# Sandwich block on eight cores: first stage by half units, with the statistics ahead of VectorE's units

## Chip, cores and metric

One Trainium2 chip, all 8 cores, one program. Each core takes one half (2048 tokens) of one of four sequences, and all 4096 tokens of that sequence for keys and values. The metric is the device time of the slowest core, in microseconds.

## The reference, cut to what matters

```python
x = x + layernorm(attention(layernorm(x)))      # 4 x 4096 tokens, 1024 wide, 16 heads of 64
x = x + layernorm(ffn(layernorm(x)))            # routed experts, two rounds, refine layer

# attention
qkv = layernorm(x) @ qkv_w.T + qkv_b
attn = softmax(q @ k.T / 8); out = (attn @ v) @ proj_w.T + proj_b
```

Only the beginning of the attention is touched: the layer norm of the 4096 tokens and the first projections (keys and queries of head pair 0, values of head pairs 0 and 1).

## The kernel before

The kernel has three blocks one behind the other: attention, projection head, feed-forward. In each, every engine runs an order of instructions written out by hand, with semaphores between engines. The attention block has a first stage (up to 162 us in the profile) and then the loop over scores, exponentials and values, which ScalarE's exponential (L665) sets the pace of. The rest of the projections is fed into that loop.

The first stage runs over 8 chunks of 512 tokens, each of 4 token tiles of 128.

- SyncE loads each token tile (`xt`, L329 and L336) into one of 8 slots. A slot is loaded again once ScalarE has normalised what was in it (`a_xn`).
- VectorE makes the statistics of a tile (`stats`: two BATCH_NORM_STATS2 at L689 and one BATCH_NORM_AGGREGATE at L695). ScalarE makes the reciprocal deviation of four tiles together (`rstd`: L625 and L627), when all four statistics are there. VectorE makes the bias from it (`center`, L702, tile `nm`), and ScalarE normalises tile by tile (`norm`, L636, tile `xn`).
- TensorE transposes a normalised tile in eight pieces (`token_tile`, L487), and ScalarE copies it out (`turned`, L642, tile `XnT`).
- TensorE works through the units of the chunk. A K or Q unit (L513) projects 512 tokens, a V unit (L528) 256 tokens; each has 16 pieces of two matmuls. The two matmuls of a piece use 64 rows of the array each and write to two banks; pieces 0 to 7 write rows 0 to 63 into one bank and rows 64 to 127 into the other, and pieces 8 to 15 the other way round. So piece 8 waits until piece 7 has landed (`t_cr`). An NK or NQ unit (L539) sums the squares of K or Q with ones: two matmuls.
- VectorE empties each unit (`unit`): K and Q with the bias (L719), then squares (L726); V by two casts (L729, L730); NK and NQ by a maximum (L734). Units use three pairs of banks in turn, and a unit starts when the one three before it has been emptied (`v_e`).

In chunks 0 to 3 the units are K, V, NK, Q, V, NQ; in chunks 4 to 7 they are K, V, NK, V. Both TensorE and VectorE go through them in this order. TensorE starts a chunk when its four tiles are turned (`a_tr`). During chunk c it also transposes the four tiles of chunk c + 1, one after each quarter of the units; VectorE makes the four statistics of chunk c + 2, one behind each quarter, and then the bias of chunk c + 2. The quarters are K | V, NK | Q | V, NQ, and one unit each in chunks 4 to 7. The orders are in `att_tensor` and `att_vector`; ScalarE's (`att_scalar`) is, for each chunk, norm 0, norm 1, turned 0, norm 2, turned 1, norm 3, turned 2, turned 3, rstd of the next chunk.

After the last unit of chunk 7 the scores begin (L550). ScalarE's first exponential waits for a shift that GpSimd makes (L380, L382) from the maxima of all NK and NQ units.

Of the kernel before, what the change touches and what calls it, by code (L numbers as in the profile page):

```python
# [19 lines left out]
def build_nc():  # L20
# [219 lines left out]
    units, first_of, weight_order = [], [0], []  # L240
# [43 lines left out]
    def unit_pieces(n):  # L284
        return 16 if units[n][0] in ("K", "Q", "V") else 1
# [21 lines left out]
    for k in range(8):  # L307
        fed[7, 12 * k + 12] = (first_of[15] + k, 0, 1)

    def quarter(c, i):  # L310
        lo, hi = max(first_of[c], 4), first_of[c + 1]
        return range(lo + (hi - lo) * i // 4, lo + (hi - lo) * (i + 1) // 4)

    def made(j):
        return first_of[8 + j]
# [165 lines left out]
    def att_tensor(t):  # L481
        def token_tile(rt):
            t.wait_ge(sem["a_xn"], rt + 1)
            if rt >= 2:
                t.wait_ge(sem["a_tr"], rt - 1)
            for c in range(8):
                mm = t.transpose(bank(rt % 2).bitcast(BF16)[:, c * 128:(c + 1) * 128],  # L487
                                 xn[:, (rt % 2) * 1024 + c * 128:(rt % 2) * 1024 + (c + 1) * 128], identb)
            mm.then_inc(sem["t_tr"], 1)

        def piece(n, k):
            kind, j, i = units[n]
            if k == 0 and n >= first_of[8]:
                t.wait_ge(sem["v_e"], n)
            elif k == 0 and n >= 3:
                t.wait_ge(sem["v_e"], n - 2)
            lo, hi = bank(unit_bank(n)), bank(unit_bank(n) + 1)
            if kind in ("WK", "WQ", "WV", "P"):
                m = weight_order.index(n)
                t.wait_ge(sem["d_w%d" % (m % 2)], 16 * (m // 2 + 1))  # L500
                for c in range(8):
                    mm = t.transpose(lo.bitcast(BF16)[:, c * 128:(c + 1) * 128],
                                     wst[m % 2][:, c * 128:(c + 1) * 128], identb)
                mm.then_inc(sem["t_u"], 1)
            elif kind in ("K", "Q"):
                if k == 0 and i == 0:
                    t.wait_ge(sem["v_e"], unit_no["W" + kind, j, 0] + 1)
                c0, kc = (0 if kind == "K" else 128), k % 8
                if k == 8:
                    t.wait_ge(sem["t_cr"], cross_no[n] + 1)  # L510
                for r in range(2):
                    s = (k // 8 + r) % 2
                    mm = t.matmul((lo, hi)[s][:, 0:256], wkqv[64 * r:64 * r + 64, kc, c0:c0 + 128],  # L513
                                  XnTv[64 * r:64 * r + 64, kc, i * 512 + s * 256:i * 512 + s * 256 + 256],
                                  start=k == 0, stop=k == 15)
                if k == 7:
                    mm.then_inc(sem["t_cr"], 1)
                if k == 15:
                    mm.then_inc(sem["t_u"], 1)
            elif kind == "V":  # L520
                kc = k % 8
                if k == 0 and i == 0:
                    t.wait_ge(sem["v_e"], unit_no["WV", j + 1, 0] + 1)
                if k == 8:
                    t.wait_ge(sem["t_cr"], cross_no[n] + 1)
                for r in range(2):
                    s = (k // 8 + r) % 2
                    mm = t.matmul((lo, hi)[s][:, 0:256],  # L528
                                  XnTv[64 * r:64 * r + 64, kc, i * 256 + s * 128:i * 256 + s * 128 + 128],
                                  wvv[64 * r:64 * r + 64, kc, :], start=k == 0, stop=k == 15)  # L530
                if k == 7:
                    mm.then_inc(sem["t_cr"], 1)
                if k == 15:
                    mm.then_inc(sem["t_u"], 1)
            else:
                m = square_no[kind[1], j, i]
                t.wait_ge(sem["v_sq"], m + 1)
                for r, ps in ((0, lo), (64, hi)):
                    mm = t.matmul(ps, onesb[r:r + 64, :], sqt[m % 2][r:r + 64, :],  # L539
                                  start=True, stop=True)  # L540
                mm.then_inc(sem["t_u"], 1)
# [39 lines left out]
        piece(3, 0)  # L581
        for c in range(8):
            t.wait_ge(sem["a_tr"], 4 * c + 4)
            for i in range(4):
                for n in quarter(c, i):
                    for k in range(unit_pieces(n)):
                        piece(n, k)
                if c < 7:
                    token_tile(4 * c + 4 + i)
        t.wait_ge(sem["g_ones"], 4)  # L590
        scores(0)
        scores(1)
# [77 lines left out]
    def att_vector(v):  # L670
# [14 lines left out]
        def stats(rt):  # L685
            s = rt % 8
            v.wait_ge(sem["d_xt%d" % s], 16 * (rt // 8 + 1))
            for hf in range(2):
                v.bn_stats(bst[:, (rt % 4) * 12 + 6 * hf:(rt % 4) * 12 + 6 * hf + 6],  # L689
                           xt[:, s * 1024 + hf * 512:s * 1024 + hf * 512 + 512])  # L690
            v.drain()
            if rt % 4 == 0 and rt >= 4:
                v.wait_ge(sem["a_rs"], rt // 4)
                v.wait_ge(sem["v_nm"], rt // 4)
            v.bn_aggr(mvv[:, rt % 4, :], bst[:, (rt % 4) * 12:(rt % 4) * 12 + 12]).then_inc(sem["v_mv"], 1)  # L695
# [8 lines left out]
        def unit(n):  # L704
            kind, j, i = units[n]
            v.wait_ge(sem["t_u"], n + 1)
            lo, hi, both = bank(unit_bank(n)), bank(unit_bank(n) + 1), bank(unit_bank(n), 2)
            if kind in ("WK", "WQ", "WV", "P"):
                if kind == "P":
                    dst = projwTv[:, :, j * 128:(j + 1) * 128]  # L710
                elif kind == "WV":
                    dst = wvv[:, :, j % 2 * 128:j % 2 * 128 + 128]
                else:
                    dst = wkqv[:, :, 0:128] if kind == "WK" else wkqv[:, :, 128:256]
                v.tensor_copy(dst, lo.bitcast(BF16).rearrange("p (c n) -> p c n", c=8)).then_inc(sem["v_e"], 1)
            elif kind in ("K", "Q"):
                dst = (Kp if kind == "K" else Qp)[j % 2][:, i * 512:(i + 1) * 512]
                bias = qkvb_pp[:, 8 + j:9 + j] if kind == "K" else qkvb_pp[:, j:j + 1]
                v.tensor_scalar(dst.rearrange("p (b n) -> p b n", b=2), both.rearrange("p (b n) -> p b n", b=2)[:, :, 0:256], bias,  # L719
                                None, ALU.add) \  # L720
                    .then_inc(sem["v_e"], 1)
                m = square_no[kind, j, i]
                if m >= 2:
                    v.wait_ge(sem["t_u"], square_sum[m - 2] + 1)
                v.wait_ge(sem["v_e"], n + 1)
                v.tensor_tensor(sqt[m % 2], dst, dst, ALU.mult).then_inc(sem["v_sq"], 1)  # L726
            elif kind == "V":
                slots = slice(j % 4, j % 4 + 2)
                v.tensor_copy(Vpv[:, slots, 2 * i, 0:3:2, :], lo[:, 0:256].rearrange("p (s a c) -> p s a c", s=2, a=2))  # L729
                v.tensor_copy(Vpv[:, slots, 2 * i + 1, 0:3:2, :],  # L730
                              hi[:, 0:256].rearrange("p (s a c) -> p s a c", s=2, a=2)).then_inc(sem["v_e"], 1)
            else:
                dst = km[:, 2 * i:2 * i + 2] if kind == "NK" else qm[:, 2 * i:2 * i + 2]
                v.tensor_reduce(dst, both.rearrange("p (b n) -> p b n", b=2), AX.X, ALU.max).then_inc(sem["v_e"], 1)  # L734
            if kind in ("NK", "NQ") and n == normed(j):
                v.drain()
                v.tensor_reduce(km[:, 16:17], km[:, 0:16], AX.X, ALU.max)
                v.tensor_reduce(qm[:, 8:12], qm[:, 0:8].rearrange("p (i a) -> p i a", a=2), AX.X, ALU.max)
                if j > 0:
                    v.wait_ge(sem["g_ns"], j)  # L740
                v.drain()
                v.tensor_scalar(nsq, qm[:, 8:12], km[:, 16:17], None, ALU.mult).then_inc(sem["v_bd"], 1)  # L742
# [34 lines left out]
        center(1)  # L777
        v.wait_ge(sem["d_bias"], 16)
        for c in range(8):
            for i in range(4):  # L780
                for n in quarter(c, i):
                    unit(n)
                if c < 6:
                    stats(4 * c + 8 + i)
            if c < 6:
                center(c + 2)
            if c == 6:
                v.wait_ge(sem["g_iota"], 4)
                v.tensor_scalar(sselb, sselb, pidx[:, 0:1], None, ALU.is_equal)
# [936 lines left out]
```

## Time and profile before

| | us |
|---|---|
| median of 3 runs (lowest, highest) | 2409.43 (2331.13, 2550.09) |
| the profiled execution | 2344.69 |
| its span (slowest core, core 4) | 2343.1 |
| spans of the eight cores | 2320.2 to 2343.1 |
| first stage, until the first exponential | 162.14 |

Matmuls are pipelined, so that start times, not busy times, give TensorE's pace. "Idle" in brackets is the time for which an engine stood before the row, with what ended it.

### The profile page before, as it was taken

What the parts mean: (1) busy time and instruction counts of PE and PEld (TensorE: products, weight loads), DVE (VectorE), ACT (ScalarE), POOL (GpSimd) and SP (SyncE); (2) the same over time, 40 slices, a digit from 0 to 9 for tenths busy, and PEclk for the clock granted to TensorE, in tenths of its full rate; (3) what the DMA queues carried; (4) which work ended last, traced back from release to release, by engine and by line L of the source; (5) the groups of instructions that cost most, each with busy time, mean ns of one, the idle gap of its engine ahead of it and who ended that gap; (6) DMA issues with size and microseconds to landing.
All of it is one profiled execution on the core that took longest, in us unless ns stands there. A gap on an engine that the chain in (4) does not pass through costs nothing. (4 is left out here: it accounts for less than half of the span.)

```text
span 2343.1 us, 51034 instructions; the slowest of 8 cores (2320.2 to 2343.1 us)
## 1 busy us (share of the span) xinstructions
PE 2005.9 (86%) x17328; PEld 1192.1 (51%) x17328; DVE 1209.5 (52%) x1783; ACT 1713.3 (73%) x2063; POOL 337.1 (14%) x420
## 2 busy tenths in 40 slices
PE   3789999999999999999886956797979797989875
PEld 2555656565665656655332424363636454554533
DVE  4643343343433334333111846859595959686770
ACT  3558999999999999999996344756566565566542
POOL 1011020110202011011030410002020212121212
PEclk9778999999999999999998968999999899999988
DMA  7332030210303111011382750034443535352546
GB/s 171 113 61 53 11 62 11 40 42 11 67 11 55 27 29 36 11 43 23 63 106 46 239 184 4 24 118 144 136 160 120 186 110 196 113 185 86 189 162 216
DMA packets 160371, 214.62 MB, mean 92 GB/s; under 512 B 80048, under 2 KB 82096, under 8 KB 160128
## 3 DMA queue, kind: packets, MB, share of 16 engines
q1 hardware_dynamic: 107344, 160.76, 22.0%
q0 software_dynamic: 52784, 50.59, 11.6%
q8 instruction: 156, 2.56, 0.5%
q14 instruction: 87, 0.71, 0.1%
HBM read 206.56 MB, written 29.49 MB: 101 GB/s over the span
## 5 line engine op out<-in xcount | busy, mean ns | idle before, releaser
L665 ACT ACTIVATE Ab<-pf,nshift 128x1024 bf16<-128x1024 f32 x1024 | 1061.0, 1122 | 53.9 <-PE pf L558 21.3
L558 PE MATMUL pf<-Ab,Vp 64*128 64x512 bf16 x4096 | 644.7, 379 | 5.1 <-DVE Ssum L748 0.6
L550 PE MATMUL pf<-Qp,Kp 64*128 64x512 bf16 x2048 | 406.6, 381 | 57.5 <-ACT Ab L665 52.3
L1281 ACT ACTIVATE T<-pf 128x512 f32<-128x512 f32 x480 | 261.5, 605 | 104.4 <-PE pf L1114 38.5
L558 PEld LDWEIGHTS pf<-Ab,Vp 64*128 64x128 bf16 x4096 | 241.1, 94 | 114.3 <-issue 98.9
L550 PEld LDWEIGHTS pf<-Qp,Kp 64*128 64x128 bf16 x2048 | 123.6, 94 | 267.4 <-issue 214.3
L513 PE MATMUL pf<-XnT,wkq 64*128 64x256 bf16 x3072 | 238.8, 275 | 13.2 <-ACT XnT L642 10.2
L513 PEld LDWEIGHTS pf<-XnT,wkq 64*128 64x128 bf16 x3072 | 169.6, 96 | 74.9 <-issue 25.5
L1177 PE MATMUL pf<-ring,hrT 128*128 128x512 bf16 x512 | 140.0, 402 | 46.4 <-DMA ring<-s_fw 45.8
L528 PE MATMUL pf<-wv,XnT 64*128 64x256 bf16 x2048 | 163.2, 285 | 2.5 <-PE pf L528 2.0
L1109 PE MATMUL pf<-CW,HL 128*128 128x512 bf16 x480 | 142.3, 408 | 19.2 <-ACT T L1281 17.9
L719 DVE TENSOR_SCALAR Kp<-pf,qkvb_pp 128x512 bf16<-128x512 f32 x64 | 48.0, 750 | 174.6 <-PE pf L513 174.2
L528 PEld LDWEIGHTS pf<-wv,XnT 64*128 64x128 bf16 x2048 | 115.8, 99 | 40.0 <-issue 17.2
L1114 PE MATMUL pf<-CW,HG 128*128 128x512 bf16 x480 | 131.4, 383 | 0.0
L1025 PE MATMUL pf<-intT,ring 128*128 128x256 bf16 x1024 | 115.8, 274 | 13.1 <-ACT intT L1251 8.3
L380 POOL TENSOR_TENSOR nsqh<-nsqh 128x4 f32<-128x4 f32 x8 | 8.3, 1036 | 791.0 <-DVE nsqh L742 791.0
L1025 PEld LDWEIGHTS pf<-intT,ring 128*128 128x128 bf16 x1024 | 99.9, 98 | 27.4 <-issue 15.4
L1177 PEld LDWEIGHTS pf<-ring,hrT 128*128 128x128 bf16 x512 | 49.9, 100 | 118.8 <-issue 67.9
L729 DVE CAST Vp<-pf 128x256 bf16<-128x256 f32 x64 | 27.1, 423 | 156.2 <-PE pf L528 156.2
L1612 POOL TENSOR_SCALAR fve<-fmv 128x1 f32<-128x1 f32 x16 | 6.1, 381 | 653.0 <-DVE fmv L1460 653.0
L734 DVE TENSOR_REDUCE km<-pf 128x2 f32<-128x1024 f32 x64 | 78.2, 1222 | 38.7 <-PE pf L539 38.6
L748 DVE COPY Ssum<-pf 128x1024 f32<-128x1024 f32 x32 | 39.1, 1223 | 114.3 <-PE pf L558 114.3
(228 smaller groups left out, 2806.7 us busy)
## 6 DMA issues: line engine op xcount, KB each, us to landing
ring<-s_fw SPq DMA_DIRECT2D x384, 256.0 KB, 4.6
xt<-xb SPq DMA_DIRECT2D x32, 512.0 KB, 4.6
f2f<-fw POOLq DMA_DIRECT2D x32, 256.0 KB, 3.7
rb<-s_rc SPq DMA_DIRECT2D x64, 128.0 KB, 2.9
hx<-xb SPq DMA_DIRECT2D x16, 512.0 KB, 5.8
s_x<-hx SPq DMA_DIRECT2D x16, 512.0 KB, 3.9
XB<-s_x POOLq DMA_DIRECT2D x16, 512.0 KB, 5.8
XI<-s_x SPq DMA_DIRECT2D x16, 512.0 KB, 4.4
```

What stands on the lines that cost most here:

```text
L513: mm = t.matmul((lo, hi)[s][:, 0:256], wkqv[64 * r:64 * r + 64, kc, c0:c0 + 128], XnTv[64 * r:64 * r + 64, kc, i * 512 + s * 256:i * 512 + ...
L528: mm = t.matmul((lo, hi)[s][:, 0:256], XnTv[64 * r:64 * r + 64, kc, i * 256 + s * 128:i * 256 + s * 128 + 128], wvv[64 * r:64 * r + 64, kc ...
L550: mm = t.matmul(bank(2 * (p % 2) + a), Kp[j % 2][64 * a:64 * a + 64, kt * 128:(kt + 1) * 128], Qp[j % 2][64 * a:64 * a + 64, qb * 512:(qb ...
L558: mm = t.matmul(bank(4 + a), Vpw[64 * r:64 * r + 64, j % 4, kt, 64 * a:64 * a + 128], Abuf[p % 4][64 * r:64 * r + 64, a * 512:(a + 1) * 51 ...
L665: a.activation(out=Abuf[p % 4], in_=bank(2 * (p % 2), 2), func=AF.Exp, scale=0.125, bias=nshift[:, p // 32:p // 32 + 1]).then_inc(sem["a_e ...
L719: v.tensor_scalar(dst.rearrange("p (b n) -> p b n", b=2), both.rearrange("p (b n) -> p b n", b=2)[:, :, 0:256], bias, None, ALU.add) \
L734: v.tensor_reduce(dst, both.rearrange("p (b n) -> p b n", b=2), AX.X, ALU.max).then_inc(sem["v_e"], 1)
L1025: mm = t.matmul(ps, weights(kc), rhs[kc], start=kc == 0, stop=kc == last)
L1109: t.matmul(ps, HLv[it][:, c, tok], CWv[:, c, cols], start=c == 0, stop=False)
L1114: mm = t.matmul(ps, HGv[it][:, c, tok], CWv[:, c, cols], start=False, stop=c == 3)
L1177: mm = t.matmul(bank(4 + hf), hrTv[:, i, b * 128:(b + 1) * 128], ring[:, base + hf * 512:base + hf * 512 + 512], start=False, stop=i == 15)
L1281: a.activation(out=TS[slot][:, hf * 512:(hf + 1) * 512], in_=bank(n % 4), func=func) \
```

## The change

TensorE does a chunk's units in two groups: the first three (K, V, NK) and the rest (Q, V, NQ, or V alone). In each group it first does pieces 0 to 7 of every 16-piece unit, then a token tile, then pieces 8 to 15 of them and the NK or NQ unit, then a token tile. VectorE keeps the order of its units, but does the statistics of chunk c + 2 ahead of units: ahead of K, of V, of the fourth and of the fifth unit in chunks 0 to 3; ahead of K, of V, and two ahead of the last V in chunks 4 and 5. The bias stays behind the last unit of the chunk.

```diff
-    def quarter(c, i):
-        lo, hi = max(first_of[c], 4), first_of[c + 1]
-        return range(lo + (hi - lo) * i // 4, lo + (hi - lo) * (i + 1) // 4)
+    def chunk_units(c):
+        return range(max(first_of[c], 4), first_of[c + 1])
+
+    def halves(c):
+        ns = chunk_units(c)
+        return [ns[0:3], ns[3:]]
...
         for c in range(8):
             t.wait_ge(sem["a_tr"], 4 * c + 4)
-            for i in range(4):
-                for n in quarter(c, i):
-                    for k in range(unit_pieces(n)):
-                        piece(n, k)
-                if c < 7:
-                    token_tile(4 * c + 4 + i)
+            for h in range(2):
+                for phase in range(2):
+                    for n in halves(c)[h]:
+                        if unit_pieces(n) == 16:
+                            for k in range(8 * phase, 8 * phase + 8):
+                                piece(n, k)
+                        elif phase == 1:
+                            piece(n, 0)
+                    if c < 7:
+                        token_tile(4 * c + 4 + 2 * h + phase)
...
         for c in range(8):
-            for i in range(4):
-                for n in quarter(c, i):
-                    unit(n)
+            ns = chunk_units(c)
+            before = {ns[0]: (0,), ns[1]: (1,), ns[3]: (2,) if c < 4 else (2, 3)}
+            if c < 4:
+                before[ns[4]] = (3,)
+            for n in ns:
                 if c < 6:
-                    stats(4 * c + 8 + i)
+                    for i in before.get(n, ()):
+                        stats(4 * c + 8 + i)
+                unit(n)
             if c < 6:
                 center(c + 2)
```

## Rows read from the trace of the kernel before

**Rows 1.** The page of the profiled execution, its head.

```profile
span 2343.1 us, 51034 instructions; the slowest of 8 cores (2320.2 to 2343.1 us)
```

**Rows 2.** Waits, 0 to 260 us: who waited for whom; us, times, longest.

```profile
PE pf L487 <- ACT xn L636: 31.0, 10, 14.8
...
ACT rs L625 <- DVE mv L695: 16.3, 7, 7.1
```

**Rows 3.** Timeline of TensorE, chunks 0 to 3: start, us, what, idle before.

```profile
45.50 1.01 PE L487 MATMUL pf<-identb,xn 128*128 128x128 bf16 x8 [6.71 <-ACT xn L636]
46.44 1.89 PE L528 MATMUL pf<-wv,XnT 64*128 64x256 bf16 x16
...
63.02 0.68 PE L487 MATMUL pf<-identb,xn 128*128 128x128 bf16 x8 [1.76 <-ACT xn L636]
...
98.02 0.73 PE L487 MATMUL pf<-identb,xn 128*128 128x128 bf16 x8 [1.42 <-ACT xn L636]
...
105.76 0.70 PE L487 MATMUL pf<-identb,xn 128*128 128x128 bf16 x8
106.39 1.23 PE L528 MATMUL pf<-wv,XnT 64*128 64x256 bf16 x16
...
108.81 0.46 PE L539 MATMUL pf<-sqt,onesb 64*128 64x512 bf16 x2
109.20 0.70 PE L487 MATMUL pf<-identb,xn 128*128 128x128 bf16 x8
```

**Rows 4.** Timeline of all engines, 109 to 170 us.

```profile
109.99 1.02 ACT L642 ACTIVATE XnT<-pf 128x1024 bf16<-128x1024 bf16 x1 [2.41 <-PE pf L487]
...
111.27 2.60 PE L513 MATMUL pf<-XnT,wkq 64*128 64x256 bf16 x32 [1.37 <-ACT XnT L642]
...
112.66 0.30 ACT L625 ACTIVATE rs<-mv,eps_pp 128x4 f32<-128x4 f32 x1 [1.65 <-DVE mv L695]
...
113.82 2.37 ACT L636 ACTIVATE xn<-xt,nm,rs 128x1024 bf16<-128x1024 f32 x2 [0.59 <-DVE nm L702]
...
115.32 0.87 PE L487 MATMUL pf<-identb,xn 128*128 128x128 bf16 x8 [1.45 <-ACT xn L636]
...
129.59 0.69 PE L487 MATMUL pf<-identb,xn 128*128 128x128 bf16 x8 [1.12 <-ACT xn L636]
...
152.20 1.23 PE L513 MATMUL pf<-XnT,wkq 64*128 64x256 bf16 x16 [1.37 <-ACT XnT L642]
...
153.58 1.23 PE L513 MATMUL pf<-XnT,wkq 64*128 64x256 bf16 x16 [0.15 <-PE pf L513]
...
154.92 0.75 DVE L719 TENSOR_SCALAR Kp<-pf,qkvb_pp 128x512 bf16<-128x512 f32 x1 [3.60 <-PE pf L513]
...
162.14 4.13 ACT L665 ACTIVATE Ab<-pf,nshift 128x1024 bf16<-128x1024 f32 x4 [10.19 <-POOLq L383]
```

**Rows 5.** Timeline of the weight loads, second half of a Q unit.

```profile
104.57 0.93 PEld L513 LDWEIGHTS pf<-XnT,wkq 64*128 64x128 bf16 x16 [0.45 <-issue]
```

**Rows 6.** Groups by form, 0 to 210 us: busy us, mean ns, idle before.

```profile
L689 DVE BATCH_NORM_STATS2 bst<-xt 128x6 f32<-128x512 f32 x64 | 40.9, 681 | 15.3 <-DMA xt<-xb 15.0 <-issue 0.3
...
L734 DVE TENSOR_REDUCE km<-pf 128x2 f32<-128x1024 f32 x11 | 13.4, 1215 | 1.9 <-PE pf L539 1.9
L719 DVE TENSOR_SCALAR Kp<-pf,qkvb_pp 128x512 bf16<-128x512 f32 x12 | 9.0, 751 | 26.2 <-PE pf L513 26.2
...
L729 DVE CAST Vp<-pf 128x256 bf16<-128x256 f32 x17 | 7.2, 422 | 28.6 <-PE pf L528 28.5
...
L695 DVE BATCH_NORM_AGGREGATE mv<-bst 128x2 f32<-128x12 f32 x32 | 6.7, 209 | 3.3 <-issue 1.5
...
L726 DVE TENSOR_TENSOR sqt<-Kp 128x512 bf16<-128x512 bf16 x12 | 5.1, 426 | 1.2
```

**Rows 7.** Windows of TensorE: stretch, length, busy (x), granted clock, DMA share, GB/s.

```profile
66.00:68.00 2.00, 2.00 (x21) 0.53 0.96 293
...
70.00:72.00 2.00, 2.00 (x32) 0.81 0.36 45
```

## Prediction, made before the changed kernel was run

> **What bounds the kernel now.** I read the page first: one execution spans 2343.1 us on its slowest core [rows 1] and took 2344.7 us with what lies around the span. The change touches only the first stage, where the tokens are normalised, turned and projected. What follows (scores and exponentials) starts only when the last projection unit is evicted and the shift of the exponential is there, so a microsecond saved in the stage is a microsecond of the whole, and nothing later moves.
>
> The waits of that stretch come next [rows 2]. TensorE stood idle for 31.0 us before a token tile because ScalarE's normalised rows (xn) were late: 10 times, 14.8 us of it in the start-up wait, which the change leaves alone. Besides, each chunk starts with a wait for the last turned tile (XnT), 1.37 us in chunks 4 and 7 [rows 4], by estimate 11 us in eight. ScalarE in turn waited 16.3 us for VectorE's statistics, seven times.
>
> The timeline of TensorE gives the beat [rows 3]. I measure from the first token tile inside a chunk to the same tile of the next: 45.50, 63.02, then 98.02 two chunks on, and 115.32, 129.59 [rows 3, 4]. So chunk 0 takes 17.52 us, chunks 1 and 2 35.00, chunk 3 17.30 and chunk 4 (without Q units) 14.27. From 129.59 to the first matmul of chunk 7 at 152.20 are 22.61 us, and from there to the first exponential at 162.14 9.94 us [rows 4].
>
> How a boundary works now: the tile that ends chunk 3 starts at 109.20 [rows 3]; ScalarE turns it at 109.99 to 111.01, then stands 1.65 us until VectorE has done its last statistics, because these come behind the V casts and the reduction of NQ. Logarithm at 112.66, first norm at 113.82, tile at 115.32 [rows 4]. TensorE, which started K at 111.27, had run out of work 1.45 us before that tile [rows 4]. TensorE sets the rest of the chunk, VectorE and ScalarE the boundary.
>
> **The crossings.** Each K, Q or V unit has two halves; before the second one TensorE waits until the first has drained. The weight-load row shows the price: 0.45 us of idle ahead of 16 loads that take 0.93 us [rows 5]. The stage has 28 such units (8 K, 4 Q, 16 V). Afterwards a half of another unit (0.93 us) or a token tile (0.63 us from tile start to the next half, 105.76 to 106.39 [rows 3]) lies in between, in all but the last V: 27 crossings, 27 x 0.45 = 12 us of TensorE's time. That is an upper figure, since not all of it is on the path afterwards.
>
> **What the halves cost.** NK and NQ need the squares that VectorE makes of the evicted unit. From the start of K's second half to its eviction are 1.34 us (153.58 to 154.92) [rows 4]; eviction and square take 0.75 + 0.43 us [rows 6], with a small gap 1.3 us. So the squares are there 2.7 us after the second half starts. Before, a whole V unit and mostly a tile lay in between. Now only V's second half does: NK could start 0.93 + 1.04 = 1.97 us behind K's second half (1.04 is what a V's second half takes until the NQ behind it: 106.39 to 108.81 less 0.93 + 0.45 [rows 3, 5]), so TensorE waits some 0.75 us at NK and at NQ, 12 times in the stage, 9 us. Nothing in the trace shows this wait; its bounds are 0 (if the drain of the second half hides it) and 1.3 us (a full eviction plus square), and I take 0.75 as worked out. Behind NK stand a token tile and the next pair of units; they are late with it. I also expect the V unit of the second pair to find its bank held: it waits for the first V's cast, and VectorE now does 1.57 us of statistics (2 x 0.68 + 0.21 [rows 6]) ahead of that cast: 0.35 us, bounds 0 and 1.57.
>
> By the Trainium skill (TensorE: Matmul & The Clock Gate, Part 1, its lines on engine queue depths), VectorE's queue is strict FIFO. That rule speaks against placing statistics ahead of evictions. What it would do here is the third rival below.
>
> **What becomes the bound.** With 12 us of drains gone from TensorE, I follow VectorE's chain in a chunk with Q, from tile to tile, because the next chunk's bias (nm) stands behind all of VectorE's units: tile to K's second half 0.63; to the eviction 1.34; K and square 1.3; statistics 1.57; V casts 0.85 (2 x 0.42); NK reduction 1.22; statistics 1.57; Q and square 1.3; statistics 1.57; V casts 0.85; NQ reduction 1.22; bias and step to the norm 0.36; norm and step to the tile 1.5 (113.82 to 115.32). Sum 15.3 us [rows 3, 4, 6]. VectorE then still waits some 0.4 us for Q (its statistics are done a little before Q's second half has drained), so 15.7. The first statistics of the chunk lie in the open time ahead of K's eviction and cost nothing; if that cover were gone they would cost 1.57 us a chunk. TensorE's own sum with the new waits is 8 halves of 0.93, 4 tiles of 0.63 and 0.25 to change over, 2 x 0.39 for NK and NQ (108.81 to 109.20), 1.37 at the start, 1.5 for squares, 0.35 for the bank and 0.5 for the tile: 15.5. The two are close; VectorE is the bound by little.
>
> The boundary without VectorE's delay: ScalarE is free at 111.01 and statistics are ready, so logarithm to norm 1.16 us (112.66 to 113.82) and 1.5 more put the tile at 113.7, 2.4 us after K's first matmul. Two first halves need 2.1 us of TensorE, so the tile's wait falls from 1.45 to 0.3 us, or 0.8 when the bias is late.
>
> **The sum.** Chunks 1 to 3: 52.3 us now, 3 x 15.7 = 47.1 then: 5.2 saved. Chunk 0: its matmuls after the tile run at the low clock (1.89 us for 16, where chunk 3 has 1.23 [rows 3]), which makes the eviction some 0.5 later: 16.2 in place of 17.5: 1.3 saved. Chunk 4: 0.63 + 1.34 + 1.3 + 1.57 + 0.85 + 1.22 + 3.14 (two statistics in a row, since all of a chunk without Q sits ahead of its last V), then 0.4 to the logarithm, 1.16 and 1.5: 13.1 in place of 14.27: 1.2 saved. Chunks 5 and 6: the same chain gives 13.1 for chunk 5, and the rest is TensorE with the turned tiles: 22.5 in place of 22.6: 0.1. Chunk 7, on whose NK the shift of the first exponential hangs: K's second half starts 2 x 0.93 us after its first and the squares are there 2.7 later, 4.6, in place of 1.38 + 1.0 + 1.38 + 1.04 = 4.8 now: 0.2 saved. Together 8.0 us. Against the profiled execution: 2344.7 - 8.0 = 2336.7 us.
>
> The DMAs don't change in number. Input tiles are loaded once ScalarE has normalised the tile in that slot, one chunk and more ahead of the statistics, and late in the stage nothing waited for them; no DMA queue gets an instruction more or in another order. All four loads of a chunk may be issued a little earlier.
>
> The three runs shown have a median of 2409.4 and go from 2331.1 to 2550.1 us, so the profiled execution lies 65 us under the median and near the lowest. The effect is smaller than that spread by far.
>
> **Rivals.** (A) The granted clock rises too. In this stage it falls to 0.53 in 66 to 68 us and is back at 0.81 in 70 to 72 [rows 7]: 0.53 is close to the lower of the two levels (1.2 GHz), 0.81 nearer the upper (2.4 GHz). The fall comes after the idle around a boundary. A pair of V halves takes 1.89 us apiece in place of 1.23 [rows 3], some 1.3 us a chunk. If the shorter waits keep the clock up in seven chunks, 9 us more: 2328. For: idle at the boundary shrinks by 1 us, and four drains a chunk go. Against: the wait for the turned tile (1.37 us) stays, new waits come at NK and NQ, and VectorE is the bound, so that most of it would not show.
>
> The Trainium skill (TensorE: Matmul & The Clock Gate, Part 1) has it that the clock is throttled by default and that activity releases it; by that rule denser halves would speak for (A). The rows agree only so far that each fall stands behind idle time.
>
> (B) Nothing gained: the drains go, the waits for squares and for the bank take their place (12 x 0.75 + 4 x 0.35 = 10.4 us against 12), and the late bias holds the tile as long as the late statistics did: 2344. For: the two sums are that close. Against: ScalarE's 1.65 us wait stands in each boundary and its cause is moved.
>
> (C) Slower: VectorE's order. Statistics ahead of K, Q and V hold each eviction; TensorE's next pair finds banks held; the bias of the next chunk stands behind everything. It decides once VectorE's chain passes 17.5 us, that is if two of the three statistics in it also delay TensorE in full (2 x 1.57 over 15.3): 18.4 us a chunk, 4 x 0.9 = 4 us, and 2 more in chunks 4 and 5, where two statistics stand together: 2351. For: 15.7 is within 2 us of that. Against: VectorE's busy work in the chain is under 12 us of the beat.
>
> (D) The change doesn't do what it says: a first half left open in its banks while another unit runs could not gain if the tile or the second unit drained TensorE just as long. Then only the boundary is gained, 3 to 4 us: 2341; it is inside the forecast's own range.
>
> **How the numbers follow.** The forecast, 4 to 12 us saved with 8.0 the likeliest, (D) within it: 0.62. (A) 0.14, (B) 0.15, (C) 0.09. Its own range against the profiled execution is 2328 to 2341. For the time measured I leave room for where the runs lie: the lowest run less the largest gain, 2331 - 17 = 2314, is the low end, and the median shown with nothing gained, 2410, the high end. A measurement of this kernel tells about 2% (47 us) from no change. All the waits of this stage on which the change can work are 16.2 us for xn, 11 for the turned tiles and 12 of drains, 39 us: 2% is out of reach for every case, up or down. Chance of faster by over 2%: 0.02, within 2%: 0.96, slower by over 2%: 0.02.
>
> **What would show it.** Right: drains before second halves vanish from the weight-load rows of this stage; ScalarE's wait for the statistics (16.3 us) falls to a few us; TensorE's wait for xn falls by some 8 us; VectorE waits little inside a chunk; the tile-to-tile beat is near 15.7 us, and the first exponential stands at about 154 in place of 162. New idle time of 0.5 to 1 us stands before NK and NQ. Wrong: a beat at 16.5 or over with VectorE idle (B); a beat under 15 with no fall of the clock (A); a first exponential later than 162 (C).

## The result, and the profile after

Over 20 runs of each kernel the median went from 2339.8 to 2331.0 us; the ratio is 0.9958 with a 95% interval of 0.9944 to 0.9971, that is 9.8 us less (6.8 to 13.1). The profiled execution took 2323.9 us. By the bound of 2% the two are the same; by its interval the changed kernel is faster by a little. The prediction stood at 8.0 us less. Its total held, its main terms did not, as the runs below show. Some executions of every kernel have cores at a lower granted clock and take longer; the ratios leave most of them out (in the last four experiments fewer), and a "mean span" below, the mean over the eight cores, leaves out all in which a core was under 0.946.

The measure that resolves the stage is the stretch from the first token tile inside chunk 0 to the first exponential, read from the timeline of every core. Its mean over the eight cores is 112.1 us before (109.9 to 116.6) and 102.4 us after (102.0 to 102.8): 9.7 us, so all of the result lies in this stretch. One us of it is not the change's: in the profiled execution of the kernel before, cores 4 and 5 had a granted clock of 0.75 and 0.79 from 44 to 150 us, where the other six had 0.90 to 0.93, and they are the two longest (116.6 and 114.0 us). The six others go from 111.1 to 102.4, 8.7 us less. The two profiled executions (2344.7 and 2323.9) lie 20.8 us apart, and the second is below the 2328 of the forecast's own range; the slowest core of the first is core 4, with its lower clock, so the 20.8 us are not all the change's either. Core 4, whose rows the prediction used, went from 116.6 (45.50 to 162.14 [rows 3, 4]) to 102.1 us; its first exponential stands at 143.8, where I had forecast 154, and 3.8 us of that are an earlier first tile (41.7), which the change does not touch.

The head of the page of the changed kernel:

```profile
span 2322.3 us, 51034 instructions; the slowest of 8 cores (2307.1 to 2322.3 us)
```

Core 4 of the changed kernel, first tile and first exponential:

```profile
41.71 1.01 PE L490 MATMUL pf<-identb,xn 128*128 128x128 bf16 x8 [5.82 <-ACT xn L643]
...
143.77 4.13 ACT L672 ACTIVATE Ab<-pf,nshift 128x1024 bf16<-128x1024 f32 x4 [9.23 <-POOLq L386]
```

The waits of its slowest core (core 2), 0 to 260 us: us, times, longest.

```profile
PE pf L490 <- ACT xn L643: 27.1, 9, 12.0
...
PEld pf L542 <- issue: 11.6, 15, 0.9
...
ACT rs L632 <- DVE mv L702: 9.1, 3, 6.7
...
PE pf L542 <- DVE sqt L733: 6.9, 11, 0.7
...
PE pf L531 <- DVE Vp L737: 0.9, 4, 0.3
```

ScalarE's wait for the statistics is down from 16.3 us [rows 2] to 9.1, of which 6.7 are the first chunk's. The new waits are there: TensorE waits for squares 11 times, 6.9 us, and for the V bank four times, 0.9 us. Its wait for normalised rows is 27.1 us against the 31.0 of [rows 2], but those rows are of core 4 with its lower clock. Core 2 against core 2 it fell by 7.6 us, 2.0 of them in the start-up wait (the row below is before the change); core 4 against core 4 by 5.8 (31.0 to 25.2), 3.0 of them in the start-up wait. I had forecast some 8 with the start-up left alone; it is 5.6 and 2.8.

```profile
PE pf L487 <- ACT xn L636: 34.7, 10, 14.0
```

A chunk of the changed kernel, from the timeline of core 2:

```profile
84.84 0.16 DVE L709 SCALAR_TENSOR_TENSOR nm<-mv,rs 128x4 f32<-128x4 f32 x1
84.95 1.28 DVE L696 BATCH_NORM_STATS2 bst<-xt 128x6 f32<-128x512 f32 x2
...
86.71 0.61 PE L490 MATMUL pf<-identb,xn 128*128 128x128 bf16 x8 [0.83 <-ACT xn L643]
87.25 1.05 PE L516 MATMUL pf<-XnT,wkq 64*128 64x256 bf16 x16
...
88.13 1.04 PE L531 MATMUL pf<-wv,XnT 64*128 64x256 bf16 x16
...
88.41 0.75 DVE L726 TENSOR_SCALAR Kp<-pf,qkvb_pp 128x512 bf16<-128x512 f32 x1 [1.76 <-PE pf L516]
...
89.61 1.28 DVE L696 BATCH_NORM_STATS2 bst<-xt 128x6 f32<-128x512 f32 x2
89.84 0.39 PE L542 MATMUL pf<-sqt,onesb 64*128 64x512 bf16 x2 [0.67 <-DVE sqt L733]
...
91.08 0.40 DVE L736 CAST Vp<-pf 128x256 bf16<-128x256 f32 x1
...
91.96 1.05 PE L531 MATMUL pf<-wv,XnT 64*128 64x256 bf16 x16 [0.20 <-DVE Vp L737]
...
98.24 0.30 ACT L632 ACTIVATE rs<-mv,eps_pp 128x4 f32<-128x4 f32 x1
...
101.15 0.61 PE L490 MATMUL pf<-identb,xn 128*128 128x128 bf16 x8 [0.82 <-ACT xn L643]
```

From tile to tile are 14.4 us (86.71 to 101.15). The logarithm at 98.24 has no idle time in front of it, where it had 1.65 [rows 4]. But look at VectorE ahead of K: it is idle for 1.76 us until K's second half, which now stands behind the tile, has drained. After that row VectorE hardly stops until its bias for the next chunk.

### The profile page after: what moved, and what is told of

The parts are those of the page before. It is cut to its first block and busy times, and to the rows that moved or that the text cites. A ratio compares the mean times of both kernels' runs of the same rounds, so it can differ in the third digit from the quotient of the medians.

```text
span 2322.3 us, 51034 instructions; the slowest of 8 cores (2307.1 to 2322.3 us)
## 1 busy us (share of the span) xinstructions
PE 1984.5 (85%) x17328; PEld 1180.8 (51%) x17328; DVE 1206.3 (52%) x1783; ACT 1713.0 (74%) x2063; POOL 336.8 (15%) x420
## 5 line engine op out<-in xcount | busy, mean ns | idle before, releaser
L531 PE MATMUL pf<-wv,XnT 64*128 64x256 bf16 x2048 | 153.3, 272 | 1.4 <-DVE Vp L737 0.9
```

Source lines behind the costliest of these rows:

```text
L531: mm = t.matmul((lo, hi)[s][:, 0:256], XnTv[64 * r:64 * r + 64, kc, i * 256 + s * 128:i * 256 + s * 128 + 128], wvv[64 * r:64 * r + 64, kc ...
```

## The experiments

All stretches below are means over eight cores, from the first token tile in chunk 0 to the first exponential; a ratio is of the whole time, to the kernel before. The first four runs take the change apart and shift its suspected costs.

**Halves only.** TensorE's loop as changed, VectorE's loop as before; the edit is against the changed kernel.

```diff
-            ns = chunk_units(c)
-            before = {ns[0]: (0,), ns[1]: (1,), ns[3]: (2,) if c < 4 else (2, 3)}
...
+            for i in range(4):
+                for n in quarter(c, i):
+                    unit(n)
+                if c < 6:
+                    stats(4 * c + 8 + i)
```

> TensorE's order by halves as in the changed kernel, VectorE's order as before it. I measure the stretch from the first token tile of chunk 0 to the first exponential, as a mean over the cores: 112.1 us before, 102.4 after. Theory (VectorE's chain and the drains together): the drains go from TensorE, but ScalarE waits again about 1.65 us at each boundary for statistics that stand behind the V casts and the NQ reduction, so the stretch is 105 to 109 us, ratio to before 0.997 to 0.999. Rival 1 (the drains are all of the gain): 102 to 103 us, ratio 0.996. Rival 2 (the boundary is all of it): 112 us, ratio 1.000.

Measured: 119.9 us, 7.8 more than before; ratio 1.0012 (0.9998 to 1.0025). It fits none of the three expectations: the drains are gone and the stage is longer. In the stretch all eight cores (117.5 to 121.6) are above all of before; without cores 4 and 5, 119.4 against 111.1. The ratio can't resolve the sign, but the mean span does: 2334.2 us over 9 executions against 2328.1 over 7 of the kernel before (single executions 2330.4 to 2336.9 and 2326.8 to 2330.3). Its timeline, core 4, at one boundary:

```profile
75.08 1.05 PE L520 MATMUL pf<-XnT,wkq 64*128 64x256 bf16 x16 [1.37 <-ACT XnT L653]
...
75.95 1.05 PE L535 MATMUL pf<-wv,XnT 64*128 64x256 bf16 x16
...
77.54 0.30 ACT L636 ACTIVATE rs<-mv,eps_pp 128x4 f32<-128x4 f32 x1 [2.71 <-DVE mv L706]
...
80.20 0.88 PE L494 MATMUL pf<-identb,xn 128*128 128x128 bf16 x8 [3.19 <-ACT xn L647]
81.01 1.89 PE L520 MATMUL pf<-XnT,wkq 64*128 64x256 bf16 x16
...
83.01 0.75 DVE L730 TENSOR_SCALAR Kp<-pf,qkvb_pp 128x512 bf16<-128x512 f32 x1 [4.51 <-PE pf L520]
...
98.26 1.01 PE L494 MATMUL pf<-identb,xn 128*128 128x128 bf16 x8 [3.19 <-ACT xn L647]
```

VectorE, which had K to empty while it waited for the tile, now has nothing for 4.5 us, and ScalarE's wait for statistics is 2.71 in place of 1.65. The drains saved on TensorE have only made its wait for the tile longer (3.19 us, where core 2 before the change had 2.15 and core 4 1.45). Part of the loss is clock: K's second half at 81.01 takes 1.89 us, at a granted clock of 0.50 from 81 to 83 us, and from 44 to 150 us the same six cores as above had 0.86 to 0.90, where before they had 0.90 to 0.93. How much of the 7.8 us this is was not taken apart.

**Statistics only.** VectorE's loop as changed, TensorE's as before; the edit is against the changed kernel.

```diff
-            for h in range(2):
-                for phase in range(2):
...
+            for i in range(4):
+                for n in quarter(c, i):
+                    for k in range(unit_pieces(n)):
+                        piece(n, k)
+                if c < 7:
+                    token_tile(4 * c + 4 + i)
```

> VectorE's order as in the changed kernel, TensorE's order as before it. Theory: the drains stay (0.45 us each), ScalarE's wait for statistics mostly goes, the tile at the boundary comes earlier: 105 to 109 us for the stretch from first tile to first exponential, ratio 0.997 to 0.999, and less than the sum of both parts is missing from either. Rival 1 (drains are all): 112 us, ratio 1.000. Rival 2 (the boundary is all): 102 to 103 us, ratio 0.996. Rival 3 (statistics ahead of evictions delay TensorE): over 112 us.

Measured: 94.1 us, 18.0 less than before and 8.3 less than with both parts; ratio 0.9925 (0.9905 to 0.9945). Better than any expectation written. The parts add up: 7.8 - 18.0 = -10.2 against -9.7 for both, and on the six cores with the undisturbed clock 8.4 - 17.0 = -8.6 against -8.7. Core 4:

```profile
69.09 2.25 PE L520 MATMUL pf<-XnT,wkq 64*128 64x256 bf16 x32 [1.37 <-ACT XnT L649]
...
71.45 0.75 DVE L726 TENSOR_SCALAR Kp<-pf,qkvb_pp 128x512 bf16<-128x512 f32 x1
71.57 0.61 PE L494 MATMUL pf<-identb,xn 128*128 128x128 bf16 x8 [0.24 <-ACT xn L643]
72.11 1.05 PE L535 MATMUL pf<-wv,XnT 64*128 64x256 bf16 x16
...
73.31 1.05 PE L535 MATMUL pf<-wv,XnT 64*128 64x256 bf16 x16 [0.15 <-PE pf L535]
...
74.18 0.40 PE L546 MATMUL pf<-sqt,onesb 64*128 64x512 bf16 x2
...
84.68 0.61 PE L494 MATMUL pf<-identb,xn 128*128 128x128 bf16 x8 [0.24 <-ACT xn L643]
```

K is emptied at 71.45, just ahead of the tile at 71.57, with no idle time, and the beat is 13.1 us (71.57 to 84.68). TensorE's wait for the tile is 0.24 us. Core 2 of the kernel before, whose clock was higher than that of core 4, shows a second thing:

```profile
76.99 0.71 PE L487 MATMUL pf<-identb,xn 128*128 128x128 bf16 x8 [2.05 <-ACT xn L636]
77.63 1.89 PE L528 MATMUL pf<-wv,XnT 64*128 64x256 bf16 x16
...
79.67 1.57 PE L528 MATMUL pf<-wv,XnT 64*128 64x256 bf16 x16 [0.15 <-PE pf L528]
...
81.06 0.39 PE L539 MATMUL pf<-sqt,onesb 64*128 64x512 bf16 x2
...
93.46 0.61 PE L487 MATMUL pf<-identb,xn 128*128 128x128 bf16 x8 [2.15 <-ACT xn L636]
```

Before, V up to NK took 3.43 us (77.63 to 81.06); with the statistics ahead it takes 2.07 (72.11 to 74.18). That is the low clock behind this boundary, 1.4 us: the granted clock was 0.50 from 77.6 to 79.5 us on core 2, and 1.00 from 72.0 to 74.2 us here. It went with the idle time. Over the whole stretch it was 0.93 on core 2 before and 0.97 here. The beat of core 2 was 16.5 us (76.99 to 93.46), so 3.4 us of a chunk are saved. The Trainium skill (TensorE: Matmul & The Clock Gate, Part 1) says that activity releases the throttle; these rows agree so far that the clock stayed up where the idle time had shrunk.

**Two statistics ahead of K.** The changed kernel with:

```diff
-            before = {ns[0]: (0,), ns[1]: (1,), ns[3]: (2,) if c < 4 else (2, 3)}
-            if c < 4:
-                before[ns[4]] = (3,)
+            before = {ns[0]: (0, 1), ns[1]: (2,), ns[3]: (3,)}
```

> The changed kernel with the statistics one place further ahead: two ahead of K (in VectorE's 1.75 us of idle time there), one ahead of V, one ahead of the fourth unit. Theory that VectorE's chain is the bound: 1.4 us of it move into idle time, TensorE becomes the bound, and 0.5 to 1 us a chunk are saved in chunks 0 to 5, so 98 to 100 us for the stretch, ratio to before 0.994 to 0.995. Rival (TensorE with its waits is already the bound): 102 us, ratio 0.996, the same as the changed kernel.

Measured: 99.4 us, 3.0 less than the changed kernel; ratio 0.9932 (0.9905 to 0.9959). As the theory had it: work taken off VectorE's chain and put into its idle time shortens the stage.

**Squares behind the tile.** The changed kernel with NK and NQ after the token tile:

```diff
                             for k in range(8 * phase, 8 * phase + 8):
                                 piece(n, k)
-                        elif phase == 1:
-                            piece(n, 0)
                     if c < 7:
                         token_tile(4 * c + 4 + 2 * h + phase)
+                for n in halves(c)[h]:
+                    if unit_pieces(n) == 1:
+                        piece(n, 0)
```

> The changed kernel with NK and NQ behind the token tile in place of ahead of it, so that the 0.67 us for which TensorE waits for the squares lie under the tile (0.54 us). Theory that VectorE's chain alone is the bound: the beat stays near 14.5 us and little is saved (under 2 us in the stretch), ratio 0.995 to 0.996. Rival (TensorE with its new waits is the bound): 11 times 0.55 us less, some 6 us, stretch 96 to 97 us, ratio 0.993.

Measured: 102.3 us, the same as the changed kernel (102.4); ratio 0.9946 (0.9926 to 0.9965). TensorE's waits for squares cost nothing in the changed kernel, since VectorE's chain ends later anyway. On core 2 the waits only moved: none at NK, but 1.89 us for the tile in place of 0.83 and 0.93 for the bank in place of 0.20. The rival is out.

The next three test that chain itself, and where the halves lose.

**First group whole.** Only Q, V, NQ (or the last V) go by halves.

```diff
                     for n in halves(c)[h]:
-                        if unit_pieces(n) == 16:
+                        if h == 0:
+                            if (n == halves(c)[0][0]) == (phase == 0):
+                                for k in range(unit_pieces(n)):
+                                    piece(n, k)
+                        elif unit_pieces(n) == 16:
```

> The changed kernel, but only the second group of each chunk (Q, V, NQ, or V) goes by halves; K, then V and NK are done whole as before the change. Known by now: statistics order alone 94.1 us from first tile to first exponential, halves alone 119.9, both 102.4. Theory (the loss of the halves is that K ends behind the chunk's first tile, so that VectorE, the bound, stands idle ahead of K's eviction): most of the loss goes, 93 to 96 us, ratio to before 0.991 to 0.993. Rival (the halves cost through the waits for squares and the bank hold, as much in the second group as in the first): 98 to 99 us, ratio 0.994 to 0.995.

Measured: 94.3 us, ratio 0.9895 (0.9859 to 0.9932); the ratio is lower than the stretch alone would make it (17.8 of 2339.8 us is 0.992, the upper part of the interval). The mean span fits the stretch: 2308.1 us over 5 executions against 2325.0 over 3, 16.9 less. The 8 us come back when the first group is done whole. This run does not say whether K or its V unit is what matters; the last run below, with K whole and V cut in two, speaks for K. The halves of the second group neither gain nor lose against the statistics alone (94.1).

**Extra statistics in the chain, and ahead of K.** Two more BATCH_NORM_STATS2 into a spare place, with one tile's statistics per chunk (`rt % 4 == 1`, between K and V; in the second kernel `rt % 4 == 0`, ahead of K). This is added work that the result doesn't need.

```diff
...
+            if rt >= 8 and rt % 4 == 1:
+                for hf in range(2):
+                    v.bn_stats(bsx[:, 6 * hf:6 * hf + 6], xt[:, s * 1024 + hf * 512:s * 1024 + hf * 512 + 512])
             v.drain()
```

> The changed kernel with two more BATCH_NORM_STATS2 (1.28 us, into a spare place) with the statistics that stand between the evictions of K and V, six times. Theory (VectorE is the bound behind K's eviction): 6 x 1.28 = 7.7 us longer, the stretch is 108 to 111 us, ratio to before 0.998 to 1.001. Rival (TensorE's own work and waits are the bound): under 3 us longer, 102 to 105 us, ratio 0.996.

> The same two extra instructions, but with the statistics ahead of K, where VectorE stands idle for 1.75 us in the changed kernel. Theory: they lie in the idle time and cost nothing, 102 to 103 us, ratio 0.996. Rival (VectorE's total load is what counts, wherever it stands): 108 to 111 us, as for the other run.

Measured: 110.6 us in the chain, 8.2 more than the changed kernel where 6 x 1.28 = 7.7 were put in; 101.9 us ahead of K, nothing more. Of the whole time the first has no ratio (too few runs to set beside before; its profiled span is 2330.4 us), the second 0.994 (0.9901 to 0.9979). The same two instructions cost their full time behind K's eviction and nothing ahead of it, where VectorE's idle time before K falls instead (1.23 and 0.57 us on core 4, in place of 1.76). That is the cleanest sign that VectorE's chain from K's eviction to the bias is the bound and that the idle time ahead of K is real.

**Tiles inside units.** VectorE as changed; TensorE does K whole, then the other units in order, with a token tile between the two halves of V, of Q and of the second V, and one behind Q (in chunks 4 to 6: inside both V, one behind NK, one at the end). The lines that it takes out are left out here.

```diff
...
+            cuts = {1: 0, 3: 1} if c < 4 else {1: 0, 3: 2}
+            if c < 4:
+                cuts[4] = 3
+            for u, n in enumerate(ns):
+                for k in range(unit_pieces(n)):
+                    if k == 8 and c < 7 and u in cuts:
+                        token_tile(4 * c + 4 + cuts[u])
+                    piece(n, k)
+                if c < 7 and u == 3 - (c >= 4):
+                    token_tile(4 * c + 6 - (c >= 4))
+                if c in (4, 5, 6) and u == 3:
+                    token_tile(4 * c + 7)
```

> VectorE's order as changed; TensorE does unit by unit as before, but most token tiles stand between the two halves of one unit (V, Q, V, and one behind Q), so that the drain lies under the tile and K still ends first. Theory (K whole and early, and drains hidden): as good as the statistics order alone or up to 1 us a chunk better, 87 to 94 us, ratio to before 0.989 to 0.993. Rival (drains hidden bring nothing, since VectorE with 11.6 of 13.1 us busy is the bound there too): 94 us, ratio 0.992.

Measured: 88.1 us, 24.0 less than before and 6.0 less than the statistics alone; ratio 0.9851 (0.9801 to 0.9900), mean span 22.6 us less (2302.4 against 2325.0, over 3 executions each). It is the fastest of all. The beat is 12.2 to 12.3 us. Its timeline on core 3:

```profile
64.05 2.25 PE L516 MATMUL pf<-XnT,wkq 64*128 64x256 bf16 x32
...
65.04 0.30 ACT L635 ACTIVATE rs<-mv,eps_pp 128x4 f32<-128x4 f32 x1 [1.24 <-DVE mv L705]
...
66.72 0.17 DVE L712 SCALAR_TENSOR_TENSOR nm<-mv,rs 128x4 f32<-128x4 f32 x1
66.82 1.29 DVE L699 BATCH_NORM_STATS2 bst<-xt 128x6 f32<-128x512 f32 x2
...
68.45 0.73 DVE L729 TENSOR_SCALAR Kp<-pf,qkvb_pp 128x512 bf16<-128x512 f32 x1
68.58 0.61 PE L490 MATMUL pf<-identb,xn 128*128 128x128 bf16 x8 [1.41 <-ACT xn L646]
...
80.91 0.61 PE L490 MATMUL pf<-identb,xn 128*128 128x128 bf16 x8 [1.49 <-ACT xn L646]
```

The last tile of a chunk is inside the last V here, so K starts at 64.05 with no wait for XnT at all (as in all chunks with Q), K is done before the tile, and no row of VectorE in the chunk has more than 0.21 us of idle time before it: its own instructions now fill the beat. The halves of the other units are still apart, with a tile between them. So hidden drains are worth something once VectorE isn't kept waiting by them. How much of the 6 us is drains and how much the XnT wait that went was not taken apart.

## Why the total held, and which step was wrong

- **The boundary.** The mechanism was right: ScalarE's wait for statistics behind the V casts and the NQ reduction sets the next tile, and the new order takes it away. Its size was far off. I gave it 3 to 4 us when alone (rival D); alone it measured 18.0, or 17.0 without cores 4 and 5. The wait that I sized it from, 1.45 us before the tile, was that of a core at a lower clock; core 2 had 2.15. It saves 1.9 us a chunk at the tile (2.15 to 0.24), and up to 1.4 us more where the clock had fallen. So rival (A), which I set aside as mostly hidden by VectorE, holds in part for the statistics alone.
- **The drains.** This step failed. I took 27 x 0.45 = 12 us of TensorE's time as part of the gain that let VectorE's chain become the bound. The drains did go (in the rows after, V follows K's first half at once), yet the halves alone made the stage 7.8 us longer, and 8.3 longer on top of the statistics.
- **Where it went wrong.** My chain had the right terms in it: tile to K's second half 0.63, to the eviction 1.34. I set their sum against the old beat, and never asked what VectorE's chain would be with K whole. With K done before the tile, VectorE empties it while ScalarE normalises, and these terms aren't in the chain. The halves don't cost the whole 2 us, as something else then sets the beat: 1.3 us a chunk (13.1 to 14.4) with the clock up in both. I even wrote that VectorE's statistics ahead of K lie "in the open time"; that open time is the loss.
- **VectorE as the bound** after the change was right: waits removed from TensorE gave nothing, statistics moved into the idle time gave 3.0 us, and 7.7 us added to the chain gave 8.2. The chain was sized at 15.7 and measured 14.4, as its instructions follow one another some 0.1 us closer than their durations add up (the cast at 91.08 takes 0.40 us and the next row of VectorE starts at 91.40), and TensorE's terms came from core 4's lower clock (tile to K's eviction 1.97 us in the sum, 1.70 measured).
- **The waits for squares** (0.75 forecast, mostly 0.67 measured, 11 times) and for the bank (0.35 forecast, 0.20 to 0.26 measured, four times) came as worked out. Those for squares are free, since they lie beside the chain; those for the bank were not tested by themselves.
- **Rival (C)**, slower by VectorE's order, is out: that order by itself is the gain. A slower kernel was hidden in the change, but in the halves. Rival (B) had the right sign for the halves' worth and the wrong cause.

So the total came out near (8.0 forecast; 9.7 measured in the stretch, 8.7 on the six cores) by luck: two errors of about equal size had opposite signs. The statistics were undervalued by some 13 us (3 to 4 against 17.0), and the halves overvalued by about as much (some 4 or 5 of the 8.0 us were theirs, against a loss of 8).

The 7.8 us of the halves alone show in the whole time as 6.1 in the mean span, the 18.0 of the statistics alone as 16.6. Open: how much of the halves' loss is clock and how much order, and how the last 6 us of the fastest run divide between hidden drains and the wait for XnT.

## What to carry to other kernels

When a change sets several things in motion on two engines, work out each alone against the kernel before; a chain that names the new bound does not say which part of the change is worth its place. Here the unit whose eviction feeds the engine that sets the beat did better to end before the wait at a boundary than behind it, even if the producer pays a drain for it. Work with no fixed place (statistics two chunks ahead) belongs where its engine stands idle for a producer, and short idle time that disappears can bring back clock besides its own length.

## What was unexpected of the hardware

The longest idle stretch of TensorE behind chunk 0 was under 2.5 us on every core before the change, and yet the granted clock fell behind 25 of the 36 boundaries between chunks on the six undisturbed cores. The length of the wait before the tile doesn't decide it by itself. On core 2 the clock of the 4 us from the tile was 0.57 to 0.62 after waits of 2.05, 2.15 and 2.20 us, and 1.00 after waits of 2.24, 1.95 and 2.11. With the wait for the tile down to 0.24 us (statistics only, core 4) it was 1.00 behind each of these boundaries. What it costs is in the rows: 16 matmuls of V in 1.89 us (at 1.2 GHz) against 1.05.
